# Expert outputs scattered to their token's rows instead of gathered, and attention steps of two heads by 512 queries

## The edit

In attention a step is two heads by 512 queries, so two score products of 512 columns stand where four of 256 stood, the second half of the rows first; the bias of the first group's heads is added in all its steps. In the expert stage 24 shared tiles go ahead of the routed ones and 8 behind them. Each row written to the sorted tiles carries two more numbers, its destination and its weight; VectorE takes them out of the loaded tile, scales the finished rows, and GpSimd writes them with one indirect write per routed tile to the token's place in DRAM (rows that pad a tile go to spare rows). The gather becomes plain loads of groups of four tiles into five slots; GpSimd adds the two outputs, VectorE adds the shared part and takes the statistics, and ScalarE, not VectorE, normalises.

```diff
@@ attention, GpSimd
+            for j in range(n):
+                pool.dma_start(slots_dram.rearrange("(b j s p) d -> b j p s d", p=P, b=B, s=SPARE)[b][j],
+                               blank[:, :, :]).then_inc(zero_done, 16)
@@ attention, TensorE: pv
-                m = pe.matmul(ps_o[VW * j:VW * j + VW, :].rearrange("p (f c) -> p f c", f=2), v[:, kt, QUAD * q + j, :],
-                              probs[:, kt, :, HALF * j:HALF * j + HALF], start=kt == 0, stop=kt == KT - 1)
+                e, jj = j // 2, j % 2
+                m = pe.matmul(ps_o[VW * j:VW * j + VW, :], v[:, kt, QUAD * q + j, :],
+                              probs[:, kt, jj, L * e:L * e + L], start=kt == 0, stop=kt == KT - 1)
@@ attention, TensorE: scores
-            bank = [ps_sc[:, 2 * f + e, :].rearrange("p (j c) -> p j c", j=2) for e in range(2)]
-            on_diagonal = q == 0 and f == kt // 2
-            for jj in range(2):
-                for e in range(2):
-                    m = pe.matmul(bank[e][:, jj, :], ks[side(e):side(e) + 64, 2 * q + jj, P * kt:P * kt + P],
-                                  qs[side(e):side(e) + 64, 2 * q + jj, HALF * f:HALF * f + HALF],
-                                  start=jj == 0, stop=not on_diagonal, skip_group_check=True)
+            bank = [ps_sc[:, 2 * jj + e, :] for e in range(2)]
+            near = q == 0
+            for e in (1, 0):
+                m = pe.matmul(bank[e], ks[side(e):side(e) + 64, 2 * q + jj, P * kt:P * kt + P],
+                              qs[side(e):side(e) + 64, 2 * q + jj, :], start=True, stop=not near, skip_group_check=True)
...
+                        m = pe.matmul(bank[e][:, cols], pick_half[side(e):side(e) + 64, half, :],
+                                      near_hi[side(e):side(e) + 64, kt // 2, half, jj, :],
+                                      start=False, stop=half == 1 and jj == 0, skip_group_check=True)
+                        if jj == 1:
+                            m = pe.matmul(bank[e][:, cols], pick_half[side(e):side(e) + 64, half, :],
+                                          near_lo[side(e):side(e) + 64, kt // 2, half, :],
+                                          start=False, stop=half == 1, skip_group_check=True)
@@ experts, sizes
-HEAD = TT // 2
+HEAD = 24
+TAG = 2
+ROW_W = D + TAG
+SLOTS = 5
@@ experts, SyncE
+                if from_routed:
+                    sp.wait_ge(dest_done, n - 2 - HEAD + 1)
...
-                sp.dma_start(y_dram[bass.ds((n - HEAD) * P, P), :], yrow[:, par, :]).then_inc(y_out[par], 16)
...
+        def got_load(g):
+            s = g % SLOTS
+            if g >= SLOTS:
+                sp.wait_ge(slot_moved[s], 32)
+            sp.dma_start(got[s], pairs_of_rows[:, GROUP * g:GROUP * g + GROUP]).then_inc(slot_moved[s], 16)
...
+        for par in range(2):
+            sp.wait_ge(y_out[par], 16 * (ROUTED // 2))
+        got_load(0)
+        for p in range(R1P + 2, PAIRS - 1):
+            loads(p, False, False, ROUTED)
+        for g in range(1, SLOTS):
+            got_load(g)
@@ experts, GpSimd
-        for i in range(TT):
-            g, t = i // GROUP, i % GROUP
-            if g:
-                pool.wait_ge(mixed, i - GROUP + 1)
-            for k in range(TOP):
-                pool.indirect_dma_start(got[:, t, k, :], None, y_dram,
-                                        bass.IndirectOffsetOnAxis(ap=slot[:, k, i:i + 1], axis=0)).then_inc(gathered[t], 16)
+        for n in range(ROUTED):
+            pool.wait_ge(dest_done, n + 1)
+            pool.wait_ge(y_scaled, n + 1)
+            pool.indirect_dma_start(y_dram, bass.IndirectOffsetOnAxis(ap=dest[:, n:n + 1], axis=0),
+                                    yrow[:, n % 2, :], None).then_inc(y_out[n % 2], 16)
+        for g in range(TT // GROUP):
+            rows = got[g % SLOTS]
+            pool.wait_ge(slot_moved[g % SLOTS], 32 * (g // SLOTS) + 16)
+            for t in range(GROUP):
+                pool.tensor_tensor(rows[:, t, 0, :], rows[:, t, 0, :], rows[:, t, 1, :], ALU.add).then_inc(mixed0, 1)
@@ experts, VectorE
+        def destination(n, par, p):
+            dve.wait_ge(x_in[par], 16 * (p + 1))
+            dve.sem_inc(waits_carried, 1)
+            dve.tensor_copy(share[:, bass.ds(n - HEAD, 1)], xrow[:, par, 1:2])
+            dve.tensor_copy(dest[:, bass.ds(n - HEAD, 1)], xrow[:, par, 0:1]).then_inc(dest_done, 1)
@@ finish_routed
-            dve.tensor_tensor(yrow[:, par:par + 1, :], ps_y[:, par:par + 1, 0:D], b2[:, e, :], ALU.add).then_inc(y_free, 1)
+            dve.tensor_tensor(plus_b2[:, :, :], ps_y[:, par:par + 1, 0:D], b2[:, e, :], ALU.add).then_inc(y_free, 1)
+            dve.wait_ge(y_free, n + 1)
...
+            dve.tensor_scalar(yrow[:, par:par + 1, :], plus_b2[:, :, :], share[:, bass.ds(n - HEAD, 1)], None, ALU.mult).then_inc(y_scaled, 1)
```

More of the change, by code:

```diff
@@ L40 @@
 SUB = 32
+SPARE = 3
 JOBS = {
@@ L357, in clear_slots @@
         def clear_slots(b):
-            n = slots_dram.shape[0] // P // B
-            pool.dma_start(slots_dram.rearrange("(b j p) d -> b p j d", p=P, b=B)[b],
-                           zeros[:, :, :].to_broadcast((P, n, D))).then_inc(zero_done, 16)
+            n = slots_dram.shape[0] // P // B // SPARE
+            if isinstance(b, int) and b == 0:
+                pool.wait_ge(zero_done, 16)
+            for j in range(n):
+                pool.dma_start(slots_dram.rearrange("(b j s p) d -> b j p s d", p=P, b=B, s=SPARE)[b][j],
+                               blank[:, :, :]).then_inc(zero_done, 16)
         def near_low():
@@ L578, in row @@
                     act.wait_ge(scores_done, unit(b, q, u) + 1)
-                    if f == 0 and not (first and q == 0):
+                    if jj == 0 and not (first and q == 0):
                         act.wait_ge(pv_done, KT * (NQ * b + q - 1) + kt + 1)
-                    act.activation(probs[:, kt, f, :], ps_sc[:, 2 * f:2 * f + 2, :].rearrange("p a b -> p (a b)"),
+                    act.activation(probs[:, kt, jj, :], ps_sc[:, 2 * jj:2 * jj + 2, :].rearrange("p a b -> p (a b)"),
                                    ACT.Exp).then_inc(exp_done, 1)
@@ L1432, in expert_phase @@
     ones = sb("ones", [P, P])
-    x3 = sb("x3_all", [P, TT, D])
+    x3 = sb("x3_all", [P, TT, ROW_W])
+    row_no = sb("row_no", [P, TOP, TT])
     acc = sb("acc", [P, TT, D])
@@ L1449, in expert_phase @@
     near_experts = sb("near_experts", [1, ROUTED // 2 + 1], I32)
-    xrow = sb("xrow", [P, 2, D])
+    xrow = sb("xrow", [P, 2, ROW_W])
+    dest = sb("dest", [P, ROUTED], I32)
+    share = sb("share", [P, ROUTED])
     xT = sb("xT3", [P, KC, P])
@@ L1455, in expert_phase @@
     yrow = sb("yrow", [P, 2, D])
-    got = io[:, 0:2, :].rearrange("p a (t k d) -> p (a t) k d", k=TOP, d=D)
-    mix = io[:, 2, :].rearrange("p (t d) -> p t d", t=GROUP)
+    in_x3 = x3[:, :, :].rearrange("p i d -> p (i d)")[:, 0:(SLOTS - 1) * GROUP * TOP * D].rearrange(
+        "p (s t k d) -> p s t k d", s=SLOTS - 1, t=GROUP, k=TOP)
+    in_io = io[:, 0:2, :].rearrange("p a (t k d) -> p (a t) k d", k=TOP, d=D)
+    got = [in_x3[:, s] for s in range(SLOTS - 1)] + [in_io]
     stats = sb("stats3", [P, GROUP, 6])
-    mv = sb("mv3", [P, GROUP, 2])
-    lnv = sb("lnv3", [P, GROUP])
-    rstd = sb("rstd3", [P, GROUP])
+    mv = sb("mv3", [P, 2 * GROUP, 2])
+    lnv = sb("lnv3", [P, 2 * GROUP])
+    rstd = sb("rstd3", [P, 2 * GROUP])
     eps = sb("eps3", [P, 1])
-    result = sb("result", [P, GROUP, D])
+    shift = sb("shift3", [P, 2 * GROUP])
+    plus_b2 = sb("plus_b2", [P, 1, D])
     weights_k = sb("weights_k", [P, TOP, TT])
@@ L1493, in expert_phase @@
     y_out = [sem(f"e_y_out{p}") for p in range(2)]
-    gathered = [sem(f"e_gathered{t}") for t in range(GROUP)]
+    slot_moved = [sem(f"e_slot_moved{s}") for s in range(SLOTS)]
+    dest_done = sem("e_dest_done")
+    stamped = sem("e_stamped")
+    moved = [sem(f"e_moved{h}") for h in range(2)]
+    shift_done = sem("e_shift_done")
+    y_scaled = sem("e_y_scaled")
     mixed0 = sem("e_mixed0")
@@ L1545, in pairs @@
         single(R1P + 1, R1P + 1)
[L1546 to L1549, removed]
+        for p in range(R1P + 2, PAIRS + 1):
+            single(p, p)
     @block.sync
@@ L1555, in x_load, with slot_load @@
         def x_load(par, src):
+            sp.dma_start(xrow[:, par, TAG:], src).then_inc(x_in[par], 16)
+        def slot_load(par, src):
             sp.dma_start(xrow[:, par, :], src).then_inc(x_in[par], 16)
@@ L1564, in _, with loads @@
         sp.dma_start(b2[:, E1:, :], a["sb2"].to_broadcast((P, 1, D))).then_inc(shared_in, 16)
+        sp.dma_start(row_no[:, :, :], a["row_no"]).then_inc(shared_in, 16)
         def x3_load(c):
-            sp.dma_start(x3[:, bass.ds(GROUP * c, GROUP), :],
+            sp.dma_start(x3[:, bass.ds(GROUP * c, GROUP), TAG:],
                          x3_dram.rearrange("(i p) d -> p i d", p=P)[:, bass.ds(GROUP * c, GROUP), :]).then_inc(x3_in, 16)
         x3_load(0)
-        def loads(p, to_routed, base):
```

(164 more changed lines are left out.)

70 lines of the change are left out of this document (29 added, 41 removed).

## The computation

```python
# first: attention, n_heads = 16, head_dim = 16
scores = jnp.einsum('bqhd,bkhd->bhqk', q, k) / math.sqrt(head_dim)
scores = scores + slopes[None, :, None, None] * bias[None, None]      # bias = -|i - j|
probs = jax.nn.softmax(scores, axis=-1)
out = jnp.einsum('bhqk,bkhd->bqhd', probs, v).reshape(B, L, D)
x = _layernorm(x + out @ Wout + bout)
...
# last: experts, E = 8, H = 512, TOP_K = 2
topk_probs, topk_idx = jax.lax.top_k(router_probs, TOP_K)
weights = jnp.zeros_like(router_probs).at[jnp.arange(T)[:, None], topk_idx].add(topk_probs)
sh = jax.nn.gelu(flat @ sw1 + sb1, approximate=False)
shared_out = (sh @ sw2 + sb2) / N_SHARED
h1 = jax.nn.gelu(jnp.einsum('td,edh->teh', flat, rw1) + rb1[None], approximate=False)
expert_out = jnp.einsum('teh,ehd->ted', h1, rw2) + rb2[None]
mixed = jnp.einsum('ted,te->td', expert_out, weights)
x = _layernorm(x + shared_out + mixed)
```

## Where the time went without the edit

| | |
|---|---|
| median of 3 runs | 1329.5 us (1326.96 to 1335.85) |
| profiled execution | 1334.0 us, its span 1332.4 us, mean granted TensorE clock 0.935 |
| busy, share of the span | TensorE (PE) 88%, VectorE (DVE) 58%, ScalarE (ACT) 43%, GpSimd (POOL) 33% |

### Profiler output for the unedited kernel

How to read it: one execution, slowest core, us unless ns; L and a number is a source line. 1 busy time by engine, 2 the same in 40 slices (tenths; PEclk the granted TensorE clock), 3 DMA queues, 4 the chain that set the end, 5 groups by cost and what they waited for, 6 DMA issues and landing times. The chain is left out here.

```text
span 1332.4 us, 23560 instructions
## 1 busy us (share of the span) xinstructions
PE 1169.6 (88%) x6708; PEld 796.8 (60%) x6709; DVE 768.6 (58%) x1839; ACT 570.3 (43%) x882; POOL 439.8 (33%) x382
## 2 busy tenths in 40 slices
PE   4599999999999985799999986983999999999885
PEld 3255555555555534687788875552666666666553
DVE  4577787787877833588788873621322222222587
ACT  3066676666767771232233220320333333333353
POOL 4044544445444344422233110578000000000675
PEclk8599999999999996899999996896999999999897
DMA  7935967869678563333221110672112222222454
GB/s 148 119 65 120 149 122 137 154 130 145 124 128 162 117 178 121 121 95 96 93 89 54 48 50 16 223 242 94 48 63 63 65 65 64 66 64 66 121 175 139
DMA packets 90283, 144.63 MB, mean 109 GB/s; under 512 B 13744, under 2 KB 53808, under 8 KB 89792
## 3 DMA queue, kind: packets, MB, share of 16 engines
q1 hardware_dynamic: 78880, 107.32, 37.4%
q0 software_dynamic: 11360, 36.78, 8.8%
HBM read 65.94 MB, written 44.30 MB: 83 GB/s over the span
## 5 line engine op out<-in xcount | busy, mean ns | idle before, releaser
L625 DVE TENSOR_REDUCE mx<-ps_ring 128x1 f32<-128x512 f32 x512 | 325.2, 684 | 93.6 <-PE ps_ring L481 89.4
L581 ACT ACTIVATE probs<-ps_sc 128x1024 f32<-128x1024 f32 x256 | 255.2, 1025 | 153.7 <-PE ps_sc L459 92.0
L481 PE MATMUL ps_ring<-km,qm 48*128 48x512 f32 x512 | 204.3, 479 | 26.7 <-DMA km<-qkhi 18.5
L1665 PE MATMUL ps_up<-expert_w,xT 128*128 (+1 forms) x416 | 202.0, 609 | 12.4 <-ACT xT L1721 12.4
L1681 PE MATMUL ps_y<-expert_w,hT 128*128 (+1 forms) x832 | 202.1, 387 | 3.2 <-ACT hT L1733 3.2
L459 PE MATMUL ps_sc<-qs,ks 64*128 64x256 f32 x1024 | 169.1, 306 | 16.9 <-DMA qs<-mneg 14.9
L481 PEld LDWEIGHTS ps_ring<-km,qm 48*128 48x128 f32 x512 | 98.3, 194 | 140.0 <-DVE mx L625 78.0
L375 POOL TENSOR_TENSOR probs<-probs,near_exp 128x512 f32<-128x512 f32 x96 | 122.8, 1282 | 148.6 <-ACT probs L581 148.6
L1646 POOL DMA_INDIRECT io<-routed_scratch,slot x64 | 62.6, 978 | 326.3 <-DMA routed_scratch<-yrow 306.3
L1681 PEld LDWEIGHTS ps_y<-expert_w,hT 128*128 128x128 f32 x832 | 153.3, 194 | 21.4 <-ACT hT L1733 3.7
L1817 DVE TENSOR_TENSOR pre<-ps_up,arena 128x512 f32<-128x512 f32 x104 | 71.8, 691 | 149.1 <-PE ps_up L1665 146.6
(11 more groups left out here) (216 smaller groups left out, 1648.5 us busy)
## 6 DMA issues: line engine op xcount, KB each, us to landing
slots_scratch<-zeros POOLq DMA_DIRECT2D x8, 1152.0 KB, 5.6
xrow<-slots_scratch SPq DMA_DIRECT2D x72, 128.0 KB, 2.0
routed_scratch<-yrow SPq DMA_DIRECT2D x72, 128.0 KB, 1.7
qs<-qkhi SPq DMA_DIRECT2D x64, 128.0 KB, 5.8
ks<-qkhi SPq DMA_DIRECT2D x64, 128.0 KB, 6.2
o_scratch<-oT SPq DMA_DIRECT2D x32, 256.0 KB, 3.2
expert_w<-in_rw_dram POOLq DMA_DIRECT2D x16, 512.0 KB, 4.9
xS<-in_xT_dram SPq DMA_DIRECT2D x8, 512.0 KB, 3.3
```

Of the source, the lines that this page charges most:

```text
L481: pe.matmul(ps_ring[:, bank, :], qm[side(e):side(e) + SUB + HD, 2 * q + jj, P * qt:P * qt + P], km[side(e):side(e) + SUB + HD, 2 * q + jj, ...
L581: act.activation(probs[:, kt, f, :], ps_sc[:, 2 * f:2 * f + 2, :].rearrange("p a b -> p (a b)"), ACT.Exp).then_inc(exp_done, 1)
L625: dve.tensor_reduce(mx[:, q % 2, c:c + 1], ps_ring[:, bank, :], AX.X, ALU.max, negate=True).then_inc(mx_done, 1)
L1665: m = pe.matmul(ps_up[:, par, :], xT[:, k, :], w1[:, e, k, :], start=k == 0, stop=k == KC - 1)
```

## Timing with the edit

Slower: a run takes 0.86% more time than it did.

The kernel became slower: 1341.8 us median (1339.0 to 1346.97) against 1329.9, a ratio of 1.0086 with a 95% interval of 1.006 to 1.0112. The forecast was 1284 us. The profiled execution's span is 1342.6 us beside 1332.4.

What follows compares the result with a forecast made beforehand. One in-order program, so gains add up; attention led by TensorE (77.4 us busy in 80, VectorE 63.5). Attention 20, scatter wait 25 and tail 1 sum to 46 us less, giving 1284 us, between 1260 and 1308.

Steps and rivals of the forecast that it cites:

- Attention saves 20 us: Attention: whole-row score products run beside maxima, 0.2 to 0.3 us less per two steps, 128 times; 20 us counted.
- VectorE is busy for 79%: Attention: VectorE, at 79%, takes part of what remains of the 26 to 38 us gain, leaving 20 us counted.
- The first group's bias products cost some 6 us: Attention: the first group of heads gets more small bias products, which give back some 6 us.
- The wait for the scatter goes, 25 us with the slow restart: Expert stage: eight more shared tiles (33 us) ahead of the routed ones cover TensorE's standstill; 25 us gained.
- The tail takes 62 us, a net gain of 1: After the last routed tile: 62 us instead of 96, but the routed part ends 33 us later; about 1 us net.
- The rival of slower routed tiles by the read of the tags: Expert stage: loads wait for VectorE's tag read, 72 tiles stretch from 4.10 to 5.0 us, about 1348 us; slower by over 1%, 0.04.

## Looking back

### Why the prediction was wrong

**The main cause.** The change made one operand of attention late in seven of the eight batch rows: km, which the maxima products read. GpSimd's multiplication of a diagonal block must now wait for both exponentials of a key tile, since each holds two of the four heads; before, in the first two key tiles, it waited for the first alone. Behind that multiplication, on the same engine, stands the split of the next row's projection, and behind that the loads of the maxima operand. They were issued 22.3 us into the row, not 19.9, and landed at 29.1, not 26.7; 0.7 us of that is a longer first quarter of the row, which moves their use as well. TensorE then stood still for 2.8 us in each of seven rows (19.5 us in all, against 6.3), and the granted clock was 0.50, the lower level of 1.2 GHz, in the microseconds behind it: from 156.0 to 159.4 us in one such place, at full clock before the wait. With that one later wait alone put into the kernel before, the operand landed 1.7 us later, TensorE had the same seven waits, and the time rose by 14 us (ratio 1.0116); attention ended 17.5 us later, of the 23.7 us in the changed kernel. With the split moved ahead and the loads held to their old place in the row, all else as changed, the time fell from 1341.8 to 1326.4 us.

The Trainium skill, page "TensorE: Matmul & The Clock Gate", section "HAM oscillation — how this bites in real kernels", tells of a loop in which a wait for a load lets the clock fall on every turn; the trace agrees, with one fall in each of the seven rows of the changed kernel that waited 2.8 us, and none in the rows of the old one that waited 1.1 us.

**Step by step.**

- *Attention saves 20 us, since the score products of a step queue behind a maximum of the same half and could run side by side.* This step failed: the shape of the steps saved nothing. A step without an output product took 0.57 us to the next in the old shape (290.25 to 290.82) and 0.57 us in the new one (278.94 to 279.51). The two halves of the array already worked side by side: in the old trace the first maximum (48x512) and a score product start in the same 10 ns. That this product is of the other half follows from the order behind it: the score product that is last in the program, of the other half, starts second of the four. By their shapes both kinds of step put as many columns through each half. Two runs with the loads behind the same work in both, the split moved ahead of the multiplication, took 1334.0 us with the old steps and 1334.1 us with the new ones (uncertain by some 4 us), and TensorE waited 17 us for late operands in each. In the changed kernel the one quarter of a row that became shorter is the last, by 0.2 us.
- *VectorE is busy for 79%, so it takes only part of the gain.* The share is an average over steps of two kinds. Where a step has no projection beside it, four maxima follow each other on VectorE in 2.48 us in the old kernel (from 267.00) and 2.49 us in the new one (from 279.47), and two steps took 2.71 us in both. So at most the 0.2 us that VectorE idled in two such steps was there to gain from a faster TensorE.
- *The first group's bias products cost some 6 us.* Right: the first quarter of a row grew from 12.98 to 13.68 us, 5.6 us over 8 rows. The kernel with the new steps and the loads at their old place in the row (1326.4 us) is 6.5 us above the changed kernel with the old attention steps (1319.9 us), with an uncertainty of some 5 us.
- *What the sum left out:* the later wait of GpSimd's multiplication and what stands behind it in order, which it put at nothing without a word. The old trace showed it at the edge: 1.1 us of waiting for that operand in most batch rows, and the DMA engines busy for 0.72 to 0.83 of attention. This is the term that turned the sign: attention ended 23.7 us later, not 20 us earlier.
- *The wait for the scatter goes, 25 us with the slow restart.* The mechanism was right: 22 us of waiting are gone. But of the 25 us 16.6 arrived. From the experts' start to the last routed tile 417.7 us passed against 401.5, 16.2 us more for eight tiles more, which at 4.10 us are 33. Waits for plain loads of shared tiles grew in the same stretch, 11.0 us against 4.2, and the slow restart did not go: behind the longest of them, 7.48 us, eight products took 3.62 us, as they did behind the wait for the scatter, against 1.89 at full clock. A likely reason is that these loads now share the time with the scatter for longer; no run tested it.
- *The tail takes 62 us, a net gain of 1.* Right: 63.1 us against 95.3. Together the expert stage became 16 us shorter, not 26. With the old attention steps put back alone the kernel took 1319.9 us, 12 us less than before (ratio 0.9912). Of the 58 us between forecast and measurement, attention makes some 44, the expert stage 10 and the stage between them 2.5.
- *The rival of slower routed tiles by the read of the tags* did not happen: products of the same kind of neighbouring routed tiles still follow 4.10 us apart (1266.42 to 1270.52 in the chain of waits). The kernel became slower by another way, which the prediction did not name.

What stays open: why early loads push what follows them on the queue by 0.7 to 0.9 us, and why the plain loads of the experts wait longer. A form of the new steps without the extra bias products was not run.

### What to carry to other kernels

Follow a changed wait to the end of what stands behind it in order: an engine that is mostly idle (GpSimd here, 36% busy after the change) can still gate a queue, and an operand that already made TensorE wait 1.1 us made it wait 2.8 us when its chain moved by one exponential. Look at the start times of two operations on different halves of TensorE before counting a gain from running them side by side: if they already start together there is none. On a full in-order queue an earlier issue does not land earlier, so a place on it has to be compared with when the queue gets to it, not with when the data is ready.

### What the runs showed of the hardware

Loads of 128 KB from SBUF to SBUF rows on one queue landed 1.06 to 1.19 us after one another, 12 in a row, whenever they had been issued: maxima loads of which the first was issued 17.68 us into a batch row in one kernel and 19.86 us in another had all landed at 26.7 us in both. The Trainium skill, page "DMA: Bandwidth & Descriptors", section "Queues, rings and completion order", says that each DMA engine consumes its descriptors in ring order; the trace agrees.

A wait of TensorE of about 2 to 2.8 us between full stretches was followed by the lower clock in most places where it stood, and one of 1.1 us in none: mean granted clock from 130 to 480 us 1.00 with the short waits, 0.96 to 0.98 with the long ones. With the lower clock behind it, a wait cost about twice what it had grown by: the second and third quarter of a row together grew by 3.1 us for a wait that had grown by 1.7 us. In the one row in which a wait of 2.75 us was not followed by the lower clock, the whole row grew by 1.7 us.
